# Far decays by a product on VectorE, and constant products between two stages, in a state-space and attention kernel

**Profiler page.** How to read it: one execution, slowest core, us unless ns; L and a number is a source line. 1 busy time by engine, 2 the same in 40 slices (tenths; PEclk the granted TensorE clock), 3 DMA queues, 4 the chain that set the end, 5 groups by cost and what they waited for, 6 DMA issues and landing times. The chain is left out here.

```text
span 218.3 us, 4096 instructions; the slowest of 8 cores (217.0 to 218.3 us)
## 1 busy us (share of the span) xinstructions
PE 180.9 (83%) x1409; PEld 151.2 (69%) x1409; DVE 139.7 (64%) x462; ACT 138.8 (64%) x357; POOL 146.9 (67%) x124
## 2 busy tenths in 40 slices
PE   0089540387399999999999999999989999999993
PEld 0043210377388878998898898899967788888893
DVE  4999899899996573017355687677566363872511
ACT  2299999796884493619578778958958707730000
POOL 2000069999999979997908997997997974850000
PEclk9999696569859999999999999999999999999999
DMA  6970041000009860630099950730583005000213
GB/s 128 297 263 3 0 134 59 0 3 0 0 3 261 292 221 2 225 162 0 12 297 317 311 224 0 242 150 0 198 256 133 0 3 192 0 0 3 65 32 96
DMA packets 4707, 25.00 MB, mean 115 GB/s; under 512 B 720, under 2 KB 1104, under 8 KB 2128
## 3 DMA queue, kind: packets, MB, share of 16 engines
q1 hardware_dynamic: 4688, 24.76, 35.2%
HBM read 23.71 MB, written 1.05 MB: 113 GB/s over the span
## 5 line engine op out<-in xcount | busy, mean ns | idle before, releaser
L180 POOL TENSOR_TENSOR w_low<-w_raw,w_high 128x512 fp32r<-128x512 f32 x72 | 95.0, 1354 | 15.3 <-ACT w_high L165 15.3
L376 POOL TENSOR_TENSOR s_w<-s_g,s_e 128x512 f32<-128x512 f32 x16 | 23.9, 1514 | 26.2 <-ACT s_e L635 26.2
L165 ACT CAST w_high<-w_raw 128x2048 fp32r<-128x2048 f32 x18 | 34.4, 1909 | 0.0
L1007 PE MATMUL banks<-x_high,w_low 128*128 128x256 f32 x128 | 33.1, 295 | 0.0
L1007 PE MATMUL banks<-x_high,w_high 128*128 128x256 f32 x128 | 31.5, 282 | 0.0
L1222 ACT ACTIVATE at_scores<-at_scores,at_minima 128x128 f32<-128x128 f32 x64 | 24.8, 391 | 6.2 <-DVE at_minima L1324 6.2
L765 PE MATMUL banks<-s_w,s_v 128*64 128x64 f32 x256 | 16.5, 301 | 11.7 <-DVE s_v L544 10.8
L1007 PEld LDWEIGHTS banks<-x_high,w_low 128*128 128x128 f32 x128 | 24.4, 190 | 1.4 <-issue 1.2
L765 PEld LDWEIGHTS banks<-s_w,s_v 128*64 128x64 f32 x256 | 15.5, 211 | 13.8 <-DVE s_v L544 13.1
L1007 PEld LDWEIGHTS banks<-x_high,w_high 128*128 128x128 f32 x128 | 24.5, 191 | 0.1
L740 PE MATMUL banks<-mean_w 128*128 128x512 f32 x16 | 9.8, 784 | 11.5 <-DVE s_r L431 11.5
(11 more groups left out here) (209 smaller groups left out, 418.7 us busy)
## 6 DMA issues: line engine op xcount, KB each, us to landing
w_raw<-weights SPq DMA_DIRECT2D x20, 1024.0 KB, 8.1
out<-ff_result SPq DMA_DIRECT2D x6, 128.0 KB, 2.4
ff_lora_a_gate<-la_gate SPq DMA_DIRECT2D x1, 544.0 KB, 8.4
at_out_b<-out_b SPq DMA_DIRECT2D x1, 512.0 KB, 5.4
ff_base_b<-base_b SPq DMA_DIRECT2D x1, 512.0 KB, 6.6
ff_lora_b<-lora_bt SPq DMA_DIRECT2D x1, 512.0 KB, 10.5
s_pack<-pack SPq DMA_DIRECT2D x1, 448.0 KB, 5.8
out<-ff_result SPq DMA_DIRECT2D x4, 64.0 KB, 2.0
```

The source lines that it names most:

```text
L165: nc.scalar.copy(M.high[k][:, :], M.raw[k][:, :]).then_inc(S.w_high, 1)
L180: ins = nc.gpsimd.tensor_tensor(out=M.low[k][:, piece], in0=M.raw[k][:, piece], in1=M.high[k][:, piece].bitcast(F32), op=ALU.subtract)
L376: ins = ptt(out=w[k % NW][:, :, :, :], in0=spread(G[:, :, chunk(k)].rearrange("p c s -> p s c"), 3, NA), in1=spread(E[:, :, chunk(k)].rear ...
L1007: ins = nc.tensor.matmul(*operands, start=(m == 0), stop=(m == ALL3 - 1))
```

**Timings so far.**

| | before |
|---|---|
| median of 3 runs (lowest to highest) | 220.03 us (219.84 to 235.39) |
| the profiled execution: its time, its span | 220.07 us, 218.3 us |
| busy: PE, PEld, DVE, ACT, POOL | 83%, 69%, 64%, 64%, 67% |
| granted TensorE clock, 24.0 to 41.6 us; 41.6 to 66.0 us; from 66.0 us on | 0.69; 0.74; 1.00 |

**Reference program.**

```
dt = exp(log_dt);  A = -exp(inv_A_real) + 1j * A_imag;  dtA = A * dt
Cc = B * x * (exp(dtA) - 1) / A            # 128 channels, 64 states
V  = exp(dtA[:, :, None] * arange(1024))
h  = 2 * einsum('chn,hnl->chl', Cc, V).real
h  = h + attention(layernorm(h))           # 32 heads, 128 positions, width 1024
h  = h + feed_forward_with_lora(layernorm(h))
```

**Modification.** The last 24 of the 64 decays are no longer exponentials: ScalarE makes one, of lag 40, and VectorE multiplies decays 0 to 23 by it in one operation. The decays of lag 0, which are 1, are set by GpSimd. One of the two exponentials of the prologue, which VectorE made by a series, goes to ScalarE after the clamp. The fine turns are not wrapped by themselves, and go to SBUF instead of PSUM. A third buffer holds rounded turns. The casts of weight units 0 and 1 go from VectorE to ScalarE, later in its list, and the low part of unit 3 goes from GpSimd to VectorE. Three constant matmuls stand before the first turn back. In the projections, Q1 comes before K0, and the x_low part of VA.1 earlier.

```diff
-NV, NW, NR = 4, 4, 2
+NV, NW, NR = 4, 4, 3
-FIRST_COPY, ROUNDS_AT = 24, 56
+FIRST_COPY, MULTIPLIED = 24, 24
-WARM_UP = 8
+WARM_UP, KEPT_BUSY = 8, 3
-LOW_ON_POOL = [0, 2, 3, 5] + list(range(6, NU))
+LOW_ON_POOL = [0, 2, 5] + list(range(6, NU))
-ACC = ["VA.0", "VB.0", "VA.1", "Q0", "K0", "Q1"] + [name for parts in FILL for part in parts for name, a, b in part if b == ALL3]
+ACC = ["VA.0", "VB.0", "VA.1", "Q0", "Q1", "K0"] + [name for parts in FILL for part in parts for name, a, b in part if b == ALL3]
...
+    dec_far = banks[:, 2, 0:SEQ]
...
# gpsimd
+        nc.gpsimd.memset(dec_e[:, 0, :], 1.0)
+        nc.gpsimd.memset(dec[:, 0, :], 1.0).then_inc(consts, 1)
...
-        for u_early in (0, 2, 3):
+        for u_early in (0, 2):
             weight_low_pool(nc, pool, M, S, u_early)
...
# vector
+        mark(clamped, exp_step(0, em[0], em_i, inp[:, 0, :], None))
         for n in range(EXP_STEPS):
-            for h in range(2):
-                if n:
-                    after(expo[h])
-                mark(expo[h], exp_step(n, em[h], em_i[h], inp[:, h, :], ex[:, h, :]))
+            if n:
+                after(expo)
+            mark(expo, exp_step(n, em[1], em_i, inp[:, 1, :], ex[:, 1, :]))
...
-        mark(fine_chain, tt(fine_at, spread(u[:, :], 1, NJ), spread(M.steps[:, :], 2, SEQ), ALU.mult))
+        mark(fine_ready, tt(fine[:, :, :], spread(u[:, :], 1, NJ), spread(M.steps[:, :], 2, SEQ), ALU.mult))
...
-            after(fine_chain)
-            mark(fine_chain, ts(whole_f, fine_at, ROUND, ROUND, ALU.add, ALU.subtract))
...
-            after(fine_chain)
-            mark(fine_ready, tt(fine[:, :, :], fine_at, whole_f, ALU.subtract))
...
+        def decay_far():
+
+            dve.wait_ge(decayed, 1)
+            tt(dec[:, NB - MULTIPLIED:, :], dec[:, 0:MULTIPLIED, :], spread(dec_far, 1, MULTIPLIED), ALU.mult).then_inc(multiplied, 1)
...
-        weight_high_dve(nc, dve, M, S, 0)
+        decay_far()
         wrap(0)
         wrap(1)
-        weight_high_dve(nc, dve, M, S, 1)
+        dve.wait_ge(multiplied, 1)
+        multiply(0)
         wrap(2)
-        dve.wait_ge(decayed, 1)
-        multiply(0)
...
         weight_low_dve(nc, dve, M, S, 1)
+        weight_low_dve(nc, dve, M, S, 3)
         leave_odd(6)
...
# scalar
+        act.wait_ge(clamped, 1)
+        nc.scalar.activation(ex[:, 0, :], em[0][0][:, :], ACT.Exp).then_inc(ar_ready, 1)
...
-        for b in range(LEAD, NB):
-            ins = nc.scalar.activation(dec[:, b, :], sig[:, :], ACT.Exp, scale=float(b))
+        for b in range(LEAD, NB - MULTIPLIED):
+            nc.scalar.activation(dec[:, b, :], sig[:, :], ACT.Exp, scale=float(b))
             if b == FIRST_COPY:
                 e_swapped(0)
-            if b == ROUNDS_AT:
-                rounds(0)
-                rounds(1)
-        ins.then_inc(decayed, 1)
+        nc.scalar.activation(dec_far, sig[:, :], ACT.Exp, scale=float(NB - MULTIPLIED)).then_inc(decayed, 1)
+        rounds(0)
+        rounds(1)
         rounds(2)
...
         rounds(6)
+        weight_high(nc, act, M, S, 0)
         keep_rows(0, 0)
...
         high_even(0)
-        act.wait_ge(S.w_high, 2)
+        weight_high(nc, act, M, S, 1)
         weight_high(nc, act, M, S, 2)
...
# tensor
         product(4)
+        for n in range(KEPT_BUSY):
+            nc.tensor.matmul(banks[:, OUT_BANK[1], :], M.mean_w[:, :], spread(M.mean_w[:, :], 1, 4), start=True, stop=True)
         turn_back(0)
...
         project("VA.1", 0, DK)
+        project("VA.1", DK, 2 * DK)
         project("VB.0", 2 * DK + DK // 2, ALL3)
-        project("VA.1", DK, ALL3)
+        project("VA.1", 2 * DK, ALL3)
```

More of the change, by code:

```diff
@@ L165, in weight_high @@
     nc.scalar.copy(M.high[k][:, :], M.raw[k][:, :]).then_inc(S.w_high, 1)
[L168 to L172, removed]
 def weight_low_pool(nc, pool, M, S, u):
@@ L213, in s4d_and_norm @@
     inp = R("s4_pack", [P, 9, SEQ])
-    em, em_i = [[R(f"s4_em{h}_{k}", [P, SEQ]) for k in range(4)] for h in range(2)], [R(f"s4_em_i{h}", [P, SEQ], I32) for h in range(2)]
+    em, em_i = [[R(f"s4_em{h}_{k}", [P, SEQ]) for k in range(4)] for h in range(2)], R("s4_em_i", [P, SEQ], I32)
     ex = R("s4_exps", [P, 2, SEQ])
@@ L229, in s4d_and_norm @@
     dec_e = E2
-    fine_at = banks[:, 6:8, :].rearrange("p b (j s) -> p (b j) s", s=SEQ)
+    dec_far = banks[:, 2, 0:SEQ]
     coarse = banks[:, 4, :].rearrange("p (i s) -> p i s", s=SEQ)
     whole_c = V[0][:, 0:NM, :].rearrange("p b s -> p (b s)").rearrange("p (i s) -> p i s", s=SEQ)
-    whole_f = V[2][:, :, :].rearrange("p b s -> p (b s)").rearrange("p (i s) -> p i s", s=SEQ)
     whole_e = [V[k][:, :, :].rearrange("p b s -> p (b s)").rearrange("p (a s) -> p a s", a=NA) for k in (1, 3)]
@@ L242, in s4d_and_norm @@
     in_sem, rest_in, consts, cols = sem("in"), sem("rest_in"), sem("consts"), sem("cols")
-    pchain, expo, angle = sem("pool_chain"), [sem("exp0"), sem("exp1")], sem("angle")
+    pchain, clamped, ar_ready, expo, angle = sem("pool_chain"), sem("clamped"), sem("ar_ready"), sem("exp"), sem("angle")
     u32_ready, e_phased = sem("u32_ready"), sem("e_phased")
@@ L247, in s4d_and_norm @@
     tanh_ready, grown_chain, k_chain, g_chain = sem("tanh_ready"), sem("grown_chain"), sem("k_chain"), sem("g_chain")
-    coarse_chain, coarse_ready, fine_chain, fine_ready = sem("coarse_chain"), sem("coarse_ready"), sem("fine_chain"), sem("fine_ready")
-    decayed_e, decayed = sem("decayed_e"), sem("decayed")
+    coarse_chain, coarse_ready, fine_ready = sem("coarse_chain"), sem("coarse_ready"), sem("fine_ready")
+    decayed_e, decayed, multiplied = sem("decayed_e"), sem("decayed"), sem("multiplied")
     e_whole, frac_e, sin_e, trig, sined = sem("e_whole"), sem("frac_e"), sem("sin_e"), sem("trig"), sem("sined")
@@ L367, in _ @@
                                          base=base, pattern=[[-1, P]], channel_multiplier=1))
-        pool.sem_inc(consts, 1)
+        nc.gpsimd.memset(dec_e[:, 0, :], 1.0)
+        nc.gpsimd.memset(dec[:, 0, :], 1.0).then_inc(consts, 1)
         pool.wait_ge(g_ready, 2)
@@ L406, in _ @@
         dve.wait_ge(in_sem, 16)
+        mark(clamped, exp_step(0, em[0], em_i, inp[:, 0, :], None))
         for n in range(EXP_STEPS):
-            for h in range(2):
-                if n:
-                    after(expo[h])
-                mark(expo[h], exp_step(n, em[h], em_i[h], inp[:, h, :], ex[:, h, :]))
+            if n:
+                after(expo)
+            mark(expo, exp_step(n, em[1], em_i, inp[:, 1, :], ex[:, 1, :]))
         minus_ar, dt = ex[:, 0, :], ex[:, 1, :]
-        after(expo[0])
-        after(expo[1])
+        dve.wait_ge(ar_ready, 1)
+        after(expo)
         mark(sig_ready, stt(sig[:, :], minus_ar, -1.0, dt, ALU.mult, ALU.mult))
@@ L496, in decay_e @@
         def decay_e(h):
+            dve.wait_ge(consts, 3)
             dve.wait_ge(decayed_e, 1)
@@ L674, in _ @@
         nc.scalar.activation(M.spare[:, :], M.phase[:, 0:1], ACT.Tanh)
+        act.wait_ge(clamped, 1)
+        nc.scalar.activation(ex[:, 0, :], em[0][0][:, :], ACT.Exp).then_inc(ar_ready, 1)
         act.wait_ge(sig_ready, 1)
         nc.scalar.activation(tnh[:, :], sig[:, :], ACT.Tanh, scale=0.5).then_inc(tanh_ready, 1)
-        for a in range(NA):
+        for a in range(1, NA):
             ins = nc.scalar.activation(dec_e[:, a, :], sig[:, :], ACT.Exp, scale=float(NB * a))
@@ L684, in _ @@
         ins.then_inc(e_phased, 1)
-        for b in range(LEAD):
+        for b in range(1, LEAD):
             nc.scalar.activation(dec[:, b, :], sig[:, :], ACT.Exp, scale=float(b))
@@ L1241, in _ @@
         leave("Q0")
+        leave("Q1")
         nc.scalar.activation(M.spare[:, :], M.phase[:, 0:1], ACT.Exp)
         weight_high(nc, act, M, S, 6)
-        leave("Q1")
         for g in range(NG):
```

**Outcome.** The kernel now needs 1.7% less time.

The changed kernel takes 216.16 us (median of 4 executions, 216.12 to 216.26) against 219.84 and 220.03 us for the kernel before; the ratio is 0.9829, 95% interval 0.9805 to 0.9853. Some executions, of the kernel before too, have cores that take some 4 to 16 us longer, most of them at a lower granted clock; only undisturbed executions and cores are compared.

The account below looks back on a forecast made before the run. TensorE, dense at full clock from 66 us, was taken to bound the kernel, its start hanging on the first product. First product -4.5, casts +1.0, clock -0.5 sum to -4.0 us: 216.0 us, range 213.6 to 218.4.

Parts of the forecast that it names:

- Dense stretch at the full clock, so an earlier start is kept to the end: TensorE from 66 us: busy almost without a gap at the full clock, so starting it earlier should be kept to the end.
- Prologue -1.0 us: VectorE's prologue: one series alone at 0.33 us instead of two interleaved at 0.42, two constant exponentials gone; together -1.0 us.
- First product 4.5 us earlier, with 3.3 us for the far product: TensorE's first product: 3.5 us earlier for the decays, 4.5 in all; VectorE's 3,072-element product costs 3.3 us.
- +1.0 us given back by the casts on ScalarE: Before the turn back: casts return on ScalarE at 1.92 us each, the first just ahead of the rows' copies; +1.0 us.
- -0.5 us by the clock: Constant matmuls in 3.35 us of idle time: if they raise the 0.74 clock, transposes and first projections shorten, -0.5 us.
- No new wait: GpSimd, busy nearly throughout, starts 1 us earlier and loses a low part, so no new wait was expected from it.
- the sum of -4.0 us: Whole kernel: the prediction's terms added up, -4.0 us, giving 216.0 us.
- The way to slower that was named: Late constant matmuls push the turn back; far product and casts hold up VectorE and ScalarE: 222 us; chance of slower 0.05.

**Why the prediction was right in size, and where its steps were not.**

The cause of the measured outcome is the shorter stream of exponentials on ScalarE: with the far decays undone alone and the rest of the change kept, the kernel took 219.65 us, against 216.16 with them and about 220.0 before. By itself the rest is worth at most 0.7 us; whether the far decays give as much without it was not run. Two steps of the prediction failed: the 1.0 us that it charged for the casts on ScalarE, and the claim of no new wait, which left out VectorE. The first product of TensorE waits for VectorE's first s_v, that for ScalarE's sines, and these stood behind all 64 exponentials of the decays.

- **Dense stretch at the full clock, so an earlier start is kept to the end.** Right behind the first matmul of Q0, and not ahead of it: of the 5.7 us by which the last two products begin earlier, 1.5 are lost at the second turn of the rows (last item). Q0 begins 4.15 us earlier and the span is 3.8 us shorter. Behind Q0 0.3 us are lost, at the first transposes of the attention's scores: on every core they take about 1.30 us where they took 1.03, as TensorE stands still there until ScalarE's last exponential for them ends. With the far decays undone alone they take 1.31 us too, so this comes from another part of the change; from which was not tested.
- **Prologue -1.0 us.** Right: one series alone takes 0.32 us a step (1.92 us for six), and on the cores shown ScalarE resumes its decays behind the sines at 23.93 us, 24.97 before.
- **First product 4.5 us earlier, with 3.3 us for the far product.** Right: 4.67 us earlier on the cores shown and 5.1 by the medians, and the product took 3.35 us. The 3.3 us of the forecast were nearer than the row that it names, three times which is 3.66 us. Most of it hides behind ScalarE's three roundings and its table load, which end at 33.95 us; the first sine then waits 0.97 us for VectorE's first wraps.
- **+1.0 us given back by the casts on ScalarE.** This step failed: nothing of it is seen at the turn back. The first cast runs from 48.41 to 50.31 us, in time in which ScalarE had idled 1.70 us for VectorE's statistics, and the copy of the rows behind it begins as much earlier (54.53 to 50.22 us, -4.31) as the rows are turned (-4.31). The second moved cast holds up ScalarE's last sine, and so VectorE by 0.35 us, ahead of the wait of the last item; in the changed kernel that is the most that it can have cost. The prediction had weighed only what the casts take from ScalarE: beside them on VectorE, GpSimd's pairs of multiplications had taken 3.68 and 3.67 us, for 2.70 and 2.81 after.
- **-0.5 us by the clock.** The mechanism was right, the size fair, and the gain did not reach the end: the granted clock rose from 0.70 without the constant matmuls to 1.00 with them in the same stretch, and the last products began 1.46 us earlier on the core shown, 0.3 to 1.5 us over six cores. Without them TensorE had stood idle 3.34 us ahead of the turn back; with that time filled, eight transposes took 1.09 us for 1.97. The Trainium skill, "TensorE: Matmul & The Clock Gate", section "What's actually happening", has the array's clock passed at half or in full by how busy TensorE has been; the trace agrees, with these nearly halved durations.
- **No new wait.** The prediction spoke of GpSimd alone, and there it was right. The step that failed is that it left VectorE out: the low part that GpSimd lost went to VectorE, in front of the copies of the last odd rows, and TensorE then waited 1.39 us at the second turn. With that subtraction moved behind the rows' low parts, the kernel took 215.21 us, 0.95 us less. Without the constant matmuls, and the subtraction where the change put it, it took 215.84 us, no more than with them, since what they win is spent in this wait.

So it was luck that the sum of -4.0 us came out so near the measured -3.9. By the medians over the cores, 5.1 us were won at the first product (4.5 put down), 0.35 lost in front of the second product, 0.95 won up to the last two (0.5 put down, for the clock), 1.5 lost at the second turn and 0.3 behind Q0 (nothing put down for either). The casts' cost of 1.0 us, which wasn't there, stood for a wait on VectorE that wasn't foreseen. The way to slower that was named didn't come about: the constant matmuls ended at 53.67 us, 0.59 us before the turn back could start, the far product held up ScalarE's first sine by no more than 0.97 us, and the casts VectorE by 0.35.

The length of the two subtractions added to the wait. One takes 2.28 us on VectorE at best; the two beside GpSimd's low parts took 6.18, and two of GpSimd's pieces 3.35 and 3.34 us where the median is 1.29. The Trainium skill, "GPSIMD Engine Reference", section "Key points", says that GpSimd and VectorE contend for SBUF when a VectorE instruction has two inputs there or runs in a 2-port perf mode; the trace agrees for the two inputs, with these numbers. The far product has one input in SBUF and the other in PSUM, and beside it GpSimd's pair of multiplications took 2.70 us, as the pair before it (2.72).

**What to carry to other kernels.**

Follow the wait of the bottleneck engine back to the longest stream of like instructions, and ask which of its results can be had from others by one product on an engine that waits anyway: here 23 exponentials of 0.20 us for one product of 3.35 us. When a change moves work off one engine, look up in the list of the receiving engine what stands right behind it and who waits for that. A gain that is real at one point of the timeline can be hidden by the next meeting point, so a part that shows no effect when undone need not be worthless: try it again with the wait behind it gone. And before times of single cores are compared, look how far the cores of one execution lie apart: here 0.7 us.

**What the runs showed of the hardware.**

A broadcast input from PSUM cost VectorE's product nothing: 3,072 elements took 3.35 us, 1.09 ns each, against 1.22 us for 1,024, 1.19 ns each, with both inputs in SBUF (the fine turns of the kernel after). Two engines that subtract in SBUF at once gain little over taking turns: with the moved subtraction late in VectorE's list, two low parts of VectorE and four pieces of GpSimd took 9.2 us together, from 75.48 to 84.70 us. One after the other they would take 9.7 us, an estimate from 2.28 us for a low part at best and 1.29 for the median piece. A VectorE cast with a single input slowed GpSimd too: beside one, GpSimd's pair of multiplications took 3.68 us for 2.70.
